# The last FFN of a batch's first 512 tokens begins 16 softmax steps earlier

### Which function is being tuned?

```python
x = x + attn_a(layernorm(x))          # sigmoid attention, 4 heads
x = x + ffn(layernorm(x))
x = x + attn_b(layernorm(x))          # softmax attention, 32 heads
x = x + ffn(layernorm(x))

# attn_b
scores = jnp.einsum('bqhd,bkd->bhqk', q, k) * scale
scores = jnp.where(causal[None, None], scores + alibi[None], NEG_INF)
probs = jax.nn.softmax(scores, axis=-1)
attn = jnp.einsum('bhqk,bkd->bqhd', probs, v).reshape(B, S, H)
return attn @ Wo

# ffn
routing = jax.nn.softmax(xf @ gate_w.T, axis=1)
in_scale = routing @ in_channel_scale
out_scale = routing @ out_channel_scale
out = xf * in_scale @ jnp.sign(weight).T * out_scale + bias
```

### What does the change do?

`TAIL_AT` goes from 52 to 36. The first entry of `tail` (statistics and normalisation of tiles 0 to 3) then stands behind the 37th `pv` of a batch, in block 5, and no longer behind the 53rd, in block 6; every later entry moves by the same 16 steps. The FFN's last output tile of this part stands at step 49 and not at 65. In batch 0 the next batch's normalisation stands at step 51 and not at 67, its turn at 53 and not at 69. In steps 37 to 51 the list also holds the maxima of blocks 6 and 7. No unit is added or dropped.

```diff
-TAIL_AT = 52
+TAIL_AT = 36
```

### What did one profiled run look like?

The page is one execution under the profiler, slowest core; times in us unless marked ns, Lnnn a source line. Parts: engine busy times, 40 slices in busy tenths (PEclk is TensorE's granted clock), DMA queues, the critical chain, the costliest instruction groups (busy, mean ns, idle before and its releaser), DMA issues.

```text
span 1107.5 us, 13987 instructions
## 1 busy us (share of the span) xinstructions
PE 927.9 (84%) x5631; PEld 497.8 (45%) x5631; DVE 623.0 (56%) x885; ACT 453.8 (41%) x548; POOL 122.1 (11%) x165
## 2 busy tenths in 40 slices
PE   3899988788988888897859997887988888879965
PEld 2675744443333333443636674534433333334443
DVE  5443534775877768533344243638766885883223
ACT  1334222053464564666313322212445455556711
POOL 4530301100000000201404102020000000010020
PEclk9899989789999999898887897897999999999976
DMA  8000006250040000001020000453101300000101
GB/s 235 1 1 1 1 8 107 40 79 2 1 76 4 1 3 1 2 22 56 1 76 1 1 1 0 67 87 54 28 2 29 50 2 2 1 2 1 38 0 38
DMA packets 36730, 31.02 MB, mean 28 GB/s; under 512 B 9765, under 2 KB 31281, under 8 KB 36602
## 3 DMA queue, kind: packets, MB, share of 16 engines
q1 hardware_dynamic: 30464, 25.71, 12.2%
q10 hardware_dynamic: 6202, 4.42, 1.5%
HBM read 8.61 MB, written 4.19 MB: 12 GB/s over the span
## 4 chain that ended last, share of the span: by engine, by line
PE 61%; DVE 13%; issue 12%; ACT 10%; POOL 2%; ACTq 1%; DMA 1%; DVEq 0%; POOLq 0%
PE aux L870 12%; PE pair L1012 9%; ACT pb L823 7%; PE pair L915 6%; PE aux L1038 5%; PE pair L946 5%; PE aux L856 4%; PE pair L979 4%; DVE nmx L1237 3%; PE pair L954 3%; PE pair L924 2%; DVE xn L1116 2%; DVE st L1147 2%; DVE mx L1237 2%; PE aux L1028 2%
## 5 line engine op out<-in xcount | busy, mean ns | idle before, releaser
L823 ACT ACTIVATE pb<-pair 128x1024 f32<-128x1024 f32 x288 | 287.2, 1026 | 254.2 <-PE pair L1012 157.3
L1237 DVE TENSOR_REDUCE mx<-pair 128x2 f32<-128x1024 f32 (+3 forms) x216 | 243.9, 1180 | 43.8 <-PE pair L979 32.9
L1012 PE MATMUL pair<-qs,kst_all 64*128 64x512 f32 x576 | 138.0, 498 | 32.6 <-ACT pb L823 32.0
L870 PE MATMUL aux<-pb,vb 128*32 128x512 f32 x1152 | 157.1, 617 | 0.1
L979 PE MATMUL pair<-kst_all,qs 64*128 64x512 f32 (+3 forms) x768 | 145.5, 426 | 7.5 <-DVE nmx L1237 3.5
L1012 PEld LDWEIGHTS pair<-qs,kst_all 64*128 64x128 f32 x576 | 53.0, 191 | 138.0 <-ACT pb L823 70.0
L662 POOL TENSOR_TENSOR rstd<-ve,neghalf 128x4 f32<-128x4 f32 x16 | 16.2, 1015 | 766.2 <-DVE ve L1109 766.2
L1237 DVE TENSOR_REDUCE nmx<-pair 128x2 f32<-128x768 f32 (+3 forms) x88 | 93.7, 1121 | 11.8 <-PE pair L990 11.5
L979 PEld LDWEIGHTS pair<-kst_all,qs 64*128 64x128 f32 x768 | 72.6, 201 | 40.2 <-DVE mx L1237 20.0
L915 PE MATMUL pair<-work,xnT 128*128 128x512 f32 (+1 forms) x192 | 78.5, 556 | 3.7 <-DVE work L1155 3.4
L906 PE MATMUL pair<-ident,xn 128*128 128x128 f32 x256 | 43.1, 325 | 37.2 <-DVE xn L1116 37.2
(11 more groups left out here) (142 smaller groups left out, 920.5 us busy)
## 6 DMA issues: line engine op xcount, KB each, us to landing
qs<-qT_hi SPq DMA_DIRECT2D x128, 64.0 KB, 2.4
x<-in_L_attn_a_x_dram SPq DMA_DIRECT2D x8, 512.0 KB, 3.7
qs<-narrow SPq DMA_DIRECT2D x32, 128.0 KB, 4.3
out_dram<-x SPq DMA_DIRECT2D x8, 512.0 KB, 2.8
qs<-q_early SPq DMA_DIRECT2D x32, 64.0 KB, 2.4
qs<-h_split SPq DMA_DIRECT2D x32, 64.0 KB, 2.4
signs<-in_L_ffn_weight_dram ACTq DMA_DIRECT2D x1, 1024.0 KB, 7.4
wqkv<-in_L_attn_b_Wqkv_dram ACTq DMA_DIRECT2D x8, 128.0 KB, 5.3
```

What stands on the lines that cost most here:

```text
L823: eng.activation(pb[:, n % NPB, :, :], bank[:, :, :], ACT.Exp).then_inc(act_took, 1)
L870: mm = eng.matmul(aux[0][j * QR:(j + 1) * QR, :], vb[:, kt, :], pb[:, exp_index[u["k"]] % NPB, i, :], start=(kt == 0), stop=(kt == qt), ti ...
L1012: mm = eng.matmul(bank[:, i, :], kst[qt // 2][mine, kt * P:(kt + 1) * P], qs[mine, qt // 2 % NQS, g:g + GQ, qt % 2 * P:(qt % 2 + 1) * P], ...
L1237: eng.tensor_reduce(o, bank[:, :, 0:n * w].rearrange("p j (a w) -> p j a w", a=n), AX.X, ALU.max, negate=True).then_inc(dve_took, 1)
```

### How fast was the old version?

| | before |
|---|---|
| median of 3 runs | 1110.28 us |
| lowest to highest | 1106.51 to 1110.7 us |
| the profiled execution, its own time | 1109.19 us |
| span of the profile | 1107.5 us |
| TensorE matmuls busy | 927.9 us, 84% |
| VectorE busy | 623.0 us, 56% |
| ScalarE busy | 453.8 us, 41% |
| GpSimd busy | 122.1 us, 11% |
| mean granted TensorE clock | 0.92 |

### What did the forecast say?

TensorE and VectorE were taken to bound the maxima stretch together. Per batch 31 us growth less 24 us gain loses 7 us; with 3 us in batch 0, together 17 us, taken as 12: 1122 us, range 1103 to 1140.

### Faster or slower?

Slower: a run takes 4.1% more time than it did.

The changed kernel takes 1154.08 us (median of 4 runs, 1149.32 to 1156.36) against 1109.19 us before (now the median of four runs; 1110.28 us was that of three): the ratio is 1.0412, with a 95% interval of 1.0383 to 1.0441. It is slower by 45 us; 1122 us was forecast, with 1140 us as the upper end. The profiled execution has a span of 1151.5 us against 1107.5 us.

What follows compares the result with a forecast made beforehand.

Steps and rivals of the forecast that it cites:

- The limits of the two stretches: Softmax: TensorE and VectorE together bound block 7's maxima (36.0 and 37.2 of 42.7 us busy); behind them TensorE is full.
- What the FFN leaves behind it: Stretch behind block 7's maxima, which the FFN leaves: 54.3 us becomes 30, a gain of 24 us for each batch.
- old stall of 4.9 us: Batch 0: TensorE's stall on late inputs, 4.9 us, which the forecast said may go or return.
- What the maxima stretch takes: Stretch with block 7's maxima, which receives the FFN: growth put at 31 us, so 7 us lost per batch.
- 27 us of VectorE time: Maxima stretch: normalisation, input scalings and output tiles occupy VectorE about 27 us in which no maximum is taken.
- TensorE's 18 us: Maxima stretch: TensorE gets some 18 us of FFN work from four output tiles, logits and turns.
- The 6.7 us of idle TensorE time: Maxima stretch: TensorE's idle 6.7 us can hide only a part of the FFN work it gets.
- The discount of 5 us: Whole sum: 17 us of loss taken as 12, since long FFN matmuls let the PSUM pairs drain.
- The place of the normalisation: Maxima stretch: the FFN's normalisation counted as holding VectorE 8 us, within the occupation of about 27 us.
- Batch 0's extra: Batch 0: the next batch's normalisation adds 8 us of VectorE against a 4.9 us TensorE stall; 3 us lost.

### Why was the prediction wrong: the side was right, the growth of the maxima stretch was sized too small?

The main cause is the order of VectorE's queue. The softmax works through a batch in 8 blocks (0 to 7); VectorE reduces a block's row maxima ahead of it, and TensorE transposes their combination before the block's scores. The change puts FFN work into VectorE's order ahead of maxima that TensorE must have before it can go on. With the moved list one step later, so that the normalisations stand behind those maxima, the kernel took 1133.6 us and not 1154.08 us: 20.5 us of the 43 to 45 us, and TensorE's waits for the combined maximum fell by 20.3 us (37.0 to 16.7 us). A further 7 us by the medians, little more than the noise, goes when the FFN's other VectorE and ScalarE work is also cut to an eighth of its columns while all matmuls stay: the distance between the early and the late FFN falls from 22.8 to 15.9 us. The last 16 us are not assigned to a cause; part of them goes with a lower clock (with the cut work early 0.910 to 0.915 in four executions, late 0.918 to 0.927 in five).

Point by point:

- **The limits of the two stretches** were read rightly: beside the maxima TensorE and VectorE wait for each other, behind them the softmax alone is quick.
- **What the FFN leaves behind it.** 24 us per batch were forecast. The stretch from block 7's transposition to the last projection went from 83.0 to 56.6 us and from 74.8 to 51.9 us: 26.4 and 22.9 us. Right, though in batch 0 the gain includes an old stall of 4.9 us that went.
- **What the maxima stretch takes.** 31 us per batch were forecast. The stretch between the transpositions of blocks 6 and 7 grew by 39.3 and 39.4 us, and ahead of it came 7.3 us in batch 0 (10.0 us less a lag of 2.7 us that was there before) and 4.8 us in batch 1, with a stop of 9.1 us in each: 47 and 44 us. This is the step that failed. Nothing in the forecast leads from its 27 us of VectorE time to 31 us, and the three kinds of work that it names (8, twice 3.6, four times 1.4 us) add up to 20.8 us, not 27. Two parts were not in the sum, besides the place of the normalisation below.
  - *The granted clock.* The sum took TensorE's 18 us for the FFN at full clock. In the trace the clock of that stretch falls from 1.00 to 0.85 and 0.80, and its busy time grows by 27.0 and 32.8 us, not 18. The Trainium skill (TensorE: Matmul & The Clock Gate, What's actually happening) states that the array's clock is gated by how busy it has recently been, and that half the pulses is its default state. By that rule, many short waits would cost clock as well as time; the trace agrees in that, with the list one step later, the cut of VectorE's work brought the same stretch from 0.85 and 0.84 to 0.93 and 0.95, and removed 12.2 of 12.9 us of short waits. The single long stop has a small part: matmuls put into the stops brought the next product with the values (`pv`) back from 1.93 to 1.06 us and the way to the logits from 7.7 to 5.3 us, but the whole stretch shortened by only 0.8 us.
  - *Idle time is made, not filled.* The 6.7 us of idle TensorE time beside the maxima were to hide part of the FFN. Between the transpositions TensorE's idle time grew from 7.1 us to 19.4 us in batch 0 and 13.7 us in batch 1 (91.60 less 72.19, 91.70 less 78.02); the stop of 7.9 us by the next batch's normalisation is in the 19.4 us. The discount of 5 us, for PSUM pairs that drain during long FFN matmuls, shows nowhere in the traces.
- **The place of the normalisation.** The forecast counted its 8 us as occupation of VectorE, the same wherever it stands. The runs show that its place decides: ahead of block 6's last maxima it stopped TensorE for 9.07 us; four steps later, among block 7's maxima, for 6.4 us; one step later, where no maxima are due for two steps, for 2.3 us in all (three waits of 0.8 us at most). The list one step later was worth 20.5 us. With the FFN's normalisation alone early and all the rest late the kernel lost 10 us.
- **Batch 0's extra.** 3 us were forecast for the next batch's normalisation. It did stop TensorE for 7.9 us (before, the same transposition waited 2.3 us), and the old stall of 4.9 us on late inputs went; in sum batch 0 lost no more than batch 1 (7.3 + 39.3 - 26.4 = 20.2 us, once the 2.7 us are taken off by which it already lagged at its first transposition, against 4.8 + 39.4 - 22.9 = 21.3 us).

What stays open: with the FFN's VectorE and ScalarE work cut to an eighth, the early FFN is still 15.9 us slower by the medians, while the profiled stretches show 3.7 us. The two profiled executions differ by 4.4 us of TensorE's idle time and 7.3 us of its busy time. Whether the rest is TensorE's own (logits and output tiles beside the maxima) or a clock that stays lower in later, identical code was not separated; 4.1 us of the difference lie ahead of the first piece moved, where neither can act.

### What carries over to other kernels?

Where engines work in order and share buffers, an idle share in a stretch is room for other work only if that work does not stand in front of something the other engine waits for. Look at each piece's place in the queue of the engine that frees the buffers, and put the long piece where that engine owes nothing for its length: here one step of the list was worth 20.5 us. Price work that goes into a stretch with full clock at the clock it may leave behind: the stretch here was at 1.00 with few and short waits, and at 0.85 and 0.80 with the work in it. And before a difference between two traces is read, look where in its runs each profiled execution lies: here the same list reached one and the same instruction between 395.4 and 402.2 us.

### What did the runs show of the hardware?

- The clock also fell where no wait stood. The 32 matmuls of 8 columns for the logits run back to back, and half-rate work follows them in the kernel before, in the changed one and in those with the moved list one and four steps later. TensorE before:

```profile
458.40 1.06 PE L870 MATMUL aux<-pb,vb 128*32 128x512 f32 x8
459.40 3.74 PE L924 MATMUL pair<-gateT,xnT 128*128 128x8 f32 x32
463.07 0.99 PE L1012 MATMUL pair<-qs,kst_all 64*128 64x512 f32 x4
463.99 1.93 PE L870 MATMUL aux<-pb,vb 128*32 128x512 f32 x8
```

  The same `pv` group takes 1.06 us ahead of the logits and 1.93 us behind them, without a gap between; these are the levels of 2.4 and 1.2 GHz. In the changed kernel TensorE has no wait from 405.63 to 424.72 us, and `pv` takes 1.07 us at 412.60 us, ahead of the logits, and 1.77 us at 418.27 us, behind them. The kernel with the list one step later shows it too (logits at 956.93 us, `pv` of 1.93 us at 963.56 us).
- A stop of 9.1 us cost little clock beyond itself. The kernel with only the normalisation early has one in each batch; the stretch behind it is at 0.95 and not 1.00 and is busy for 2.6 us more, while the busy time of the whole execution is 928.1 us against 927.9 us before. With matmuls in the stop the clock behind it was 1.00, and the way to the logits 2.5 us shorter.
